# Routed-row scatters that do not wait for the scatter before, and a later wait in the last phase

**Trace summary.** How to read it: one execution, slowest core, us unless ns; L and a number is a source line. 1 busy time by engine, 2 the same in 40 slices (tenths; PEclk the granted TensorE clock), 3 DMA queues, 4 the chain that set the end, 5 groups by cost and what they waited for, 6 DMA issues and landing times.

```text
span 1120.6 us, 30152 instructions
## 1 busy us (share of the span) xinstructions
PE 1049.4 (94%) x8681; PEld 924.9 (83%) x8681; DVE 836.3 (75%) x2253; ACT 602.9 (54%) x1442; POOL 619.0 (55%) x896
## 2 busy tenths in 40 slices
PE   2999999989999986999999999999999998999997
PEld 2667766767677755999999989999999988999996
DVE  4688998989999888766665656656665655898887
ACT  3888888878889863333333334433433333333442
POOL 3337888867888876355555556556556543442000
PEclk9999999999999986999999999999999999999998
DMA  2462232223322213222222222222222233776554
GB/s 69 106 168 78 78 93 74 69 72 86 89 66 83 80 58 109 80 70 71 71 72 71 73 66 71 72 67 71 68 67 75 68 69 121 204 210 185 164 167 119
DMA packets 143579, 105.09 MB, mean 94 GB/s; under 512 B 62610, under 2 KB 136148, under 8 KB 143444
## 3 DMA queue, kind: packets, MB, share of 16 engines
q1 hardware_dynamic: 124756, 67.99, 23.0%
q0 software_dynamic: 18688, 35.42, 10.5%
HBM read 62.90 MB, written 40.44 MB: 92 GB/s over the span
## 4 chain that ended last, share of the span: by engine, by line
PE 63%; DMA 21%; issue 9%; DVE 3%; ACT 2%; POOL 1%; POOLq 0%; SPq 0%; DVEq 0%; ACTq 0%
PE bank L1140 31%; DMA y_rows<-vx,hot_rank 19%; PE bank L1181 10%; PE bank L1308 9%; PE bank L1209 4%; PE bank L1319 3%; PE bank L1286 2%; DMA vx<-xn_rows,hot_rank 1%; PE bank L1149 1%; PE bank L1221 1%; ACT vx L1037 1%; PE bank L1150 1%; PE bank L1229 1%; PE bank L1230 1%; POOL y_rows L642 0%
## 5 line engine op out<-in xcount | busy, mean ns | idle before, releaser
L1119 ACT ACTIVATE oh<-bank 128x384 fp32r<-128x384 f32 x200 | 98.4, 492 | 320.4 <-PE bank L1319 320.4
L642 POOL DMA_INDIRECT y_rows<-vx,hot_rank x136 | 133.7, 983 | 157.6 <-DMA y_rows<-vx,hot_rank 98.7
L980 DVE TENSOR_TENSOR vx<-vx,bank 128x384 f32<-128x384 f32 x200 | 110.8, 554 | 120.0 <-ACT vx L1128 90.3
L1037 ACT ACTIVATE vx<-vs,piece 128x384 f32<-128x384 f32 x352 | 188.1, 607 | 9.6 <-PE bank L1181 9.5
L1308 PE MATMUL bank<-wd,oh 128*128 (+1 forms) x600 | 177.1, 349 | 2.3 <-DVE ol L956 2.3
L635 POOL DMA_INDIRECT vx<-xn_rows,hot_rank x136 | 130.9, 963 | 64.4 <-issue 38.4
L601 POOL DMA_INDIRECT table<-ids,place x128 | 127.2, 993 | 56.6 <-issue 32.2
L1140 PE MATMUL bank<-wa_h,xh 128*128 (+1 forms) x400 | 154.4, 386 | 2.4 <-issue 0.7
L611 POOL TENSOR_SCALAR vx<-vs,piece 128x384 f32<-128x384 f32 x160 | 116.1, 738 | 65.4 <-PE bank L1181 49.5
L956 DVE TENSOR_TENSOR ol<-bank,oh 128x384 fp32r<-128x384 f32 x200 | 111.5, 558 | 43.0 <-ACT oh L1119 40.8
L1128 ACT ACTIVATE vx<-bank 128x384 f32<-128x384 f32 x200 | 98.4, 492 | 79.3 <-PE bank L1140 79.3
(11 more groups left out here) (196 smaller groups left out, 2277.1 us busy)
## 6 DMA issues: line engine op xcount, KB each, us to landing
vx<-y_rows SPq DMA_DIRECT2D x56, 192.0 KB, 2.6
vx<-xn_rows SPq DMA_DIRECT2D x64, 128.0 KB, 2.3
xin<-in_x_dram SPq DMA_DIRECT2D x32, 192.0 KB, 2.5
res_rows<-res SPq DMA_DIRECT2D x32, 192.0 KB, 2.6
xn_rows<-xn SPq DMA_DIRECT2D x32, 192.0 KB
xin<-res_rows SPq DMA_DIRECT2D x64, 96.0 KB, 2.1
out_dram<-vx SPq DMA_DIRECT2D x56, 96.0 KB, 1.7
hot_rank<-table SPq DMA_DIRECT2D x272, 0.5 KB, 1.7
```

Source lines behind the costliest of these rows:

```text
L642: pool.indirect_dma_start(y_rows, bass.IndirectOffsetOnAxis(ap=tile_dest[:, slot:slot + 1], axis=0), yo[:, slot, :], None).then_inc(y_put[ ...
L1037: ins = act.activation(vx[:, :, i, :], vs[:, :, :], ACT.Copy, scale=piece[:, i:i + 1])
```

**Old kernel.**

| | before |
|---|---|
| time, median of 3 runs (us) | 1117.37 (1117.01 to 1121.11) |
| profiled execution: its own time (us) | 1122.64 |
| profiled execution: span (us) | 1120.6 |
| TensorE busy | 1049.4 us, 94% |
| VectorE busy | 836.3 us, 75% |
| GpSimd busy | 619.0 us, 55% |
| share of the chain that ended last: TensorE, DMA, issue | 63%, 21%, 9% |
| of it `DMA y_rows<-vx,hot_rank` (scatters of routed rows) | 19% |
| first and last scatter into `y_rows` issued at (us) | 484.8, 940.8 |

**Computes.**

```python
x = x + conv_attention(layernorm(x))          # q, k, v, mixing of 16 pieces, output projection
t = x.reshape(B, S, C)                        # 8192 tokens, C = 192
n = layernorm(t)
shared = (silu(n @ Wg_s) * (n @ Wu_s)) @ Wd_s             # hidden width F = 384
top_vals, top_idx = top_k(n @ W_router + expert_bias, 2)  # 2 of 8 experts
rw = softmax(top_vals)
out_e = (silu(n @ Wg_r[e]) * (n @ Wu_r[e])) @ Wd_r[e]     # for the two chosen e
out = t + shared + sum(rw * out_e)
```

**Modification.** The dump rows become 32 x 13: each of the 32 parts of the table has 13 of its own. A scatter waits for the one before it only in the last seven routed tiles. The loads of `y_rows` for the late tiles, and the wait for all scatters ahead of them, move from step `LATE + 2` to step `LATE + 4`, which issues three of them.

```diff
-        y_rows = nc.dram_tensor("y_rows", [2 * TOKENS + FILL, C], F32, kind="Internal").ap()
+        y_rows = nc.dram_tensor("y_rows", [2 * TOKENS + FILL_ROWS * FILL, C], F32, kind="Internal").ap()
...
                     sp.dma_start(resg[:, slot, :], shared_rows(res_rows, s, -2)).then_inc(resg_in[slot], 16)
-                    if s.number() == LATE + 2:
+                if not routed(-2) and (s.number() is None or s.number() >= LATE + 4):
+                    if s.number() == LATE + 4:
                         for y in y_put:
                             sp.wait_ge(y, 16 * RT // 4)
-                    if not is_early(s, -2):
-                        sp.dma_start(yg[:, slot, :, :], routed_rows(s, -2)).then_inc(yg_in[slot], 16)
+                    for k in (-4, -3, -2) if s.number() == LATE + 4 else (-2,):
+                        if tiles(s, k):
+                            slot = s.slot(k, 4)
+                            reach(sp, b_both, s.n(k - 4 - LATE + 1))
+                            sp.dma_start(yg[:, slot, :, :], routed_rows(s, k)).then_inc(yg_in[slot], 16)
...
-            pool.iota(fill_i...[:, :, 1], [[1, FILL]], base=2 * TOKENS, channel_multiplier=0).then_inc(zero_made, 1)
+            pool.iota(fill_i...[:, :, 1], [[1, FILL]], base=2 * TOKENS, channel_multiplier=FILL).then_inc(zero_made, 1)
...
-                    reach_alone(pool, pool_passed, (tile_dest_in[slot], s.dma(-4 - EARLY, 4)), (b_yo, s.n(-4 + 1)),
-                                (y_put[s.slot(-4 - 1, 4)], s.dma(-4 - 1 - EARLY, 4)))
+                    reach_alone(pool, pool_passed, (tile_dest_in[slot], s.dma(-4 - EARLY, 4)), (b_yo, s.n(-4 + 1)))
+                    if s.number() is not None and s.number() - 4 >= LATE - E + 1:
+                        reach(pool, y_put[s.slot(-4 - 1, 4)], s.dma(-4 - 1 - EARLY, 4))
                     pool.indirect_dma_start(y_rows, ..., yo[:, slot, :], None).then_inc(y_put[slot], 16)
```

More of the change, by code:

```diff
@@ L568, in _ @@
             pool.wait_ge(ids_made, 1)
-            pool.iota(fill_i.rearrange("p (n e) -> p n e", e=ENTRY)[:, :, 1], [[1, FILL]], base=2 * TOKENS, channel_multiplier=0).then_inc(zero_made, 1)
+            pool.iota(fill_i.rearrange("p (n e) -> p n e", e=ENTRY)[:, :, 1], [[1, FILL]], base=2 * TOKENS, channel_multiplier=FILL).then_inc(zero_made, 1)
             link(pool.iota(head_i[:, :], [[1, 2 * HALF // PAIR], [0, PAIR // 2]], base=0, channel_multiplier=0))
```

**Outcome.** The edit saved 2.5% of the run time.

| | before | after |
|---|---|---|
| time, median of 4 runs each (us) | 1119.24 (1117.01 to 1122.10) | 1090.91 (1088.24 to 1094.96) |
| ratio of the times | | 0.9749, 95% interval 0.9706 to 0.9791 |
| profiled execution: its own time (us) | 1122.64 | 1089.53 |

The kernel became faster by 28.3 us, 2.5%. The forecast was 1097 us with a range of 1090 to 1107 us; the measured time lies just inside its lower end.

What follows compares the result with a forecast made beforehand. The prediction took a scatter chain at TensorE's pace, whose slow scatters starve TensorE through late gathers, as the bound. Nearly 18 us, plus 4 of 6 us, less 1 to 2 us, made about 20 us: 1097 us, range 1090 to 1107 us.

Steps and rivals of the forecast that it cites:

- the chain and TensorE run at the same pace: Routed tiles: scatter chain and TensorE both need about 3.2 us a tile, so what a slow scatter loses is never caught up.
- GpSimd, freed, needs some 2.5 us a tile and catches up: Routed tiles: without the wait GpSimd needs two issues, some 2.5 us a tile; gathers three tiles ahead hide a slow scatter.
- 18 us that were forecast for 560 to 860 us: Routed tiles: TensorE lost 3.8, 6.8 and 7.2 us in three windows; nearly all 18 us were expected back.
- the loss of 6 us where the late tiles begin (940 to 950 us): TensorE lost 6.1 us there, where SyncE waited for all routed rows and the late tiles' loads came behind it.
- the later wait returns 4 of it: Start of late tiles: loads of the next tokens go first, which should return 4 of the 6 us.
- three loads of routed rows at once hold VectorE for 1 to 2 us: First late tile: the three loads issued at once may hold VectorE for 1 to 2 us.
- The sum of 20 us: Whole kernel: expected gain of about 20 us from the routed windows and the later wait.
- The way to the other side: Routed tiles: scatters and gathers in flight delay each other, 0.1 us a tile, 14 us, about 1130 us; slower overall 0.04.
- The new dump rows cost nothing: Dump rows of the scatters: the extra rows were said to move no more bytes.

**Why the prediction was right in its mechanism and short in its sum.**

The main cause: before the change each scatter of routed rows waited for the one before it. That made a chain of 2.35 us landing and 0.83 us to the next issue, 3.18 us a tile, the same as TensorE's own pace of 3.17 to 3.18 us. About a quarter of the intervals between scatters (38 of 135) were longer, 26.1 us in all, most of it (at least 19.2 us) by a scatter that landed late, and since the chain had no spare pace none of it came back; the gathers, issued in order behind the scatters, came late in turn, and TensorE starved. With the wait between scatters taken out of all but the last seven tiles and the last phase's wait left in its old place, the kernel took 1086.85 us, a ratio of 0.9748 to the kernel before, which is the whole gain; the new dump rows, which that run also had, alone changed nothing (ratio 0.9993).

Point by point:

- That the chain and TensorE run at the same pace, and that therefore slow scatters are never caught up, held. The strongest evidence is the kernel before with 136 matmuls more, 24 us of TensorE's work: its time did not change (ratio 1.0013, 0.9986 to 1.0039). In the kernel after, the same matmuls cost some 25 us (ratio 0.9977 against 0.9749). So before the change TensorE had that time to spare because of the chain, and after it has none.
- That GpSimd, freed, needs some 2.5 us a tile and catches up held: behind a 4.38 us interval came two of 2.56 and 2.60 us. All 18 us that were forecast for 560 to 860 us, in the routed tiles, came back; each 100 us there now has 662 or 663 matmuls. Idle time alone would have shown less: TensorE was idle for 8.6 us of these 300 us. Part of the rest was lost at a lower clock: behind an idle stretch of 2.09 us the clock granted from 666 to 668 us was 0.50, the level of 1.2 GHz, and matmuls started 0.32 us apart instead of 0.18. This is no loss beside the chain's but a part of it: with the extra matmuls the granted clock stayed at 1.00 from 560 to 900 us, and the time was the same.
- That the loss of 6 us where the late tiles begin (940 to 950 us) belongs to the place of the wait for all routed rows, and that the later wait returns 4 of it, failed. The later wait alone changed nothing (ratio 1.0005, 0.9974 to 1.0036): VectorE then waited 7.5 us for the routed rows, and TensorE did 14 matmuls in 10 us. With scatters that do not wait for each other and the wait in its old place TensorE was busy all the time from 900 to 960 us. That loss was the last of the chain's lag: the scatters ran so far behind TensorE that whoever needed the last one waited.
- That three loads of routed rows at once hold VectorE for 1 to 2 us failed: in the kernel after, no wait of VectorE for these rows shows between 880 and 940 us, and TensorE is never idle from 860 to 960 us.
- The sum of 20 us was too small against 28.3 us measured. The terms: 18 us right; the 6 us came back whole rather than 4 less 1 to 2; and three windows of the kernel before had been left out (us, then busy time and matmuls of TensorE, then the other engines, its granted clock third from the end):

```profile
860.00:900.00 40.00, 39.96 (x261) 39.02 (x260) 24.90 (x51) 15.86 (x38) 23.37 (x24) 1.00 0.28 71
900.00:910.00 10.00, 9.37 (x60) 8.46 (x58) 5.38 (x12) 3.16 (x8) 5.30 (x6) 1.00 0.32 67
910.00:920.00 10.00, 8.48 (x51) 7.48 (x50) 5.17 (x11) 3.53 (x9) 4.11 (x5) 1.00 0.31 77
```

At 664 matmuls in 100 us these lack 5, 6 and 15 matmuls, 4 us. With 17.8, 6.1 and 4 us the count is 27.9 us. That 1090.91 us still came out inside the range, 0.9 us above its lower end, is owed to the width of the range and not to the sum. The fault was to discount losses that the same lag explained, and to stop counting before the end of the stretch.

- The way to the other side, that scatters and gathers in flight together delay each other, did not show: the median landing stayed 2.4 us for scatters and 2.8 us for gathers.
- The new dump rows cost nothing and bring nothing by themselves (ratio 0.9993, 0.9970 to 1.0016). Their part is that two scatters in flight do not write the same dump row, which no run tests.

The landing time, 2.35 of the 3.18 us, is what made the chain as slow as TensorE. The Trainium skill, "DMA: Bandwidth & Descriptors", section "Anatomy of one DMA — SWDGE (gpsimd) path", gives about 2.0 us of fixed cost for a DMA issued by GpSimd and a slope by bytes; an estimate by that page for a scatter of 96 KB is 2.2 us. The trace agrees roughly: 2.35 us in the chain, a median of 2.4 us.

What makes one scatter take 2.35 us and another 3 to 4.7 us was not tried, and stays open. It was not the shared dump rows: with 32 x 13 of them and nothing else changed, 44 intervals were still 3.22 us or longer, 25.5 us in all.

**What to carry to other kernels.**

A serial chain beside the bottleneck needs spare pace, not only the same pace: at equal pace every hiccup of the chain is a loss that stays, and its price is near the sum of what its slow links take above the normal one, over the whole stretch (26.1 us here, of 28.3 gained). Two in flight in place of one were enough here: with each scatter waiting for the one two before it, the kernel took 1088.72 us, ratio 0.9773 (0.9730 to 0.9815). To see whether a chain holds the bottleneck back, add work to the bottleneck engine: if the time does not move, the chain sets it. The added work must be smaller than the loss that is suspected, as the 24 us here were.

**What the runs showed that had not been expected.**

24 us of extra matmuls cost nothing in the kernel before (1114.93 us, ratio 1.0013). And the total of a wait in the profile says little of its price: GpSimd waited 75.9 us for scatters in the kernel before, where the intervals above 3.18 us came to 26 us, and 86.8 us in the same kernel with extra matmuls, where in the windows from 560 to 860 us TensorE was never idle. With the last phase's wait moved alone, the stall that this was to remove (6 us) came back as a 7.5 us wait of VectorE a step further on.
